# A two-layer graph kernel: the transposes of h move from TensorE to VectorE and a trip through DRAM

## The diff under test

For the halves of batches 1 to 6 and the first half of batch 7 (13 halves), TensorE no longer transposes h. VectorE transposes h in 32 x 32 blocks (two instructions per half) into `hb`, the SyncE queue sends `hb` to DRAM in four DMAs of 128 KB each, waits for them, and fetches it back in two of 256 KB into the buffer that held h; ScalarE and VectorE then make `ht_hi` and `ht_lo` from there. The two roundings of a half stand at positions 1 and 2 of one step (10 for the first half, 2 for the second), the transposes and the send at steps 8 and 0. The rest of the table shifts accordingly: `v` of the first half now starts at position 3 of step 10 and `z` of the second half at position 3 of step 2. The row loads of steps 7 and 15 are issued in steps 8 and 0, behind the fetch. In the prologue TensorE no longer turns the row sums (VectorE takes them from the diagonal of the summed bank), the weight products have fewer one-column matmuls, ScalarE makes the hi parts of the weights, and the lists of all engines up to the first step are reordered.

```diff
@@ -20,17 +21,19 @@
 
 
 
-SIDE = {(6, 1): ("y", 1, 0), (6, 3): ("y", 1, 1), (8, 1): ("h", 1, 0), (8, 3): ("h", 1, 1),
-        (9, 3): ("v", 1, 0), (10, 3): ("v", 1, 1), (11, 2): ("z", 1, 0), (12, 1): ("z", 1, 1),
-        (12, 3): ("v", 1, 2), (13, 2): ("v", 1, 3), (14, 1): ("y", 1, 2), (14, 3): ("y", 1, 3),
-        (0, 1): ("h", 0, 2), (0, 3): ("h", 0, 3), (1, 3): ("z", 0, 2), (2, 2): ("z", 0, 3),
-        (3, 1): ("v", 0, 4), (4, 1): ("v", 0, 5), (4, 3): ("v", 0, 6), (5, 2): ("v", 0, 7)}
-
-
-FIRST = {(0, 1): None, (0, 3): None, (1, 1): ("h", 0, 2), (1, 3): ("h", 0, 3), (2, 2): ("z", 0, 2),
-         (3, 1): ("z", 0, 3), (3, 3): ("v", 0, 4), (4, 1): None, (4, 2): ("v", 0, 5), (4, 3): None,
-         (5, 1): ("v", 0, 6), (5, 2): None, (5, 3): ("v", 0, 7), (6, 1): None, (6, 2): ("y", 1, 0)}
-LAST = {(1, 3): None, (2, 1): ("z", 0, 2), (2, 2): None, (3, 1): ("z", 0, 3), (3, 3): ("v", 0, 4)}
+
+
+SIDE = {(6, 2): ("y", 1, 0), (6, 3): ("y", 1, 1), (10, 1): ("h", 1, 0), (10, 2): ("h", 1, 1),
+        (10, 3): ("v", 1, 0), (11, 2): ("v", 1, 1), (12, 1): ("z", 1, 0), (12, 3): ("z", 1, 1),
+        (13, 2): ("v", 1, 2), (14, 1): ("y", 1, 2), (14, 3): ("y", 1, 3), (15, 2): ("v", 1, 3),
+        (2, 1): ("h", 0, 2), (2, 2): ("h", 0, 3), (2, 3): ("z", 0, 2), (3, 1): ("z", 0, 3),
+        (3, 3): ("v", 0, 4), (4, 2): ("v", 0, 5), (5, 1): ("v", 0, 6), (5, 3): ("v", 0, 7)}
+
+
+FIRST = {(1, 1): ("h", 0, 2), (1, 3): ("h", 0, 3), (2, 1): None, (2, 2): ("z", 0, 2), (2, 3): None}
+LAST = {(0, 1): ("h", 0, 2), (0, 3): ("h", 0, 3), (2, 1): ("z", 0, 2), (2, 2): None, (2, 3): None,
+        (4, 1): ("v", 0, 5), (4, 2): None, (4, 3): ("v", 0, 6), (5, 1): None, (5, 2): ("v", 0, 7),
+        (5, 3): None}
 
 
 
...
@@ -94,6 +97,11 @@
         rinv0 = sb("rinv0", [P, QT])
 
         h1 = sb("h1", [P, QT, C])
+
+
+        hb = sb("hb", [P, C // R, QT, R])
+        htf = h1.rearrange("p q c -> p (q c)").rearrange("p (k x) -> p k x", k=CH)
+        ht_dram = nc.dram_tensor("ht_dram", [C, Q], F32).ap()
         ht_hi = sb("ht_hi", [P, CH, N], F32R)
         ht_lo = sb("ht_lo", [P, CH, N], F32R)
         z_hi = sb("z_hi", [P, CH, N], F32R)
...
@@ -242,8 +257,21 @@
         def planned(table, first, b, t):
             return first[t] if b == 0 and t in first else table.get(t)
 
+        def by_pe(a, c):
+            return a == 0 or a == B - 1 and c == 1
+
+        def moved(a, c):
+
+            return NC * (a - 1) + c
+
         def weight_buf(b, t):
             return t % 4 if b == B - 1 else t % 2
+
+        def by_tile(cols):
+            return cols.rearrange("p (k g r) -> p k g r", k=QT, g=G)
+
+        def by_group(cols):
+            return cols.rearrange("p (g k r) -> p k g r", g=G, k=QT)
 
         def half(tile, j):
 
@@ -289,10 +317,25 @@
                 if 2 * a + c >= HALVES:
                     sp.wait_ge(stored, (2 * a + c - HALVES + 1) * LOAD)
                 elif a == 2:
-                    sp.wait_ge(setup_pe, 1)
+                    sp.wait_ge(setup_pe, 2)
                     sp.wait_ge(w_ready, 1)
                 for g in (0, 2, 1, 3):
                     sp.dma_start(xs[R * g:R * g + R, s:s + QT], x_v[a, c, g]).then_inc(x_got[c], 16)
+
+            def send_h(a, c):
+                sp.wait_ge(hb_ready, 2 * moved(a, c) + 2)
+                for k in range(CH):
+                    sp.wait_ge(htf_in[k], 16 * moved(a, c))
+                for g in range(G):
+                    sp.dma_start(ht_dram.rearrange("(e l) (g x) -> g l e x", l=R, g=G)[g],
+                                 hb[R * g:R * g + R].rearrange("l e k x -> l e (k x)")).then_inc(hb_out, 16)
+
+            def fetch_h(a, c):
+                sp.wait_ge(hb_out, LOAD * (moved(a, c) + 1))
+                if moved(a, c) > 0:
+                    sp.wait_ge(ht_lo_ready, nth(4, a, 2 * c - 1))
+                for k in range(CH):
+                    sp.dma_start(htf[:, k], ht_dram[P * k:P * k + P]).then_inc(htf_in[k], 16)
 
             def store(a, c):
                 s = x_tile(a, QT * c)
...
@@ -325,9 +368,9 @@
             load_nat(0, 4)
             load_nat(0, 5)
             load_x(1, 0)
-            load_rows(4)
             load_x(1, 1)
             load_nat(0, 6)
+            load_rows(4)
             load_nat(0, 7)
             load_rows(5)
             load_nat(1, 0)
@@ -337,8 +380,15 @@
 
             for b in range(B):
                 for t in range(TILES):
-                    if t % 4 == 3 and 4 * b + t // 4 + 7 < 4 * B:
+                    if t in (3, 11) and 4 * b + t // 4 + 7 < 4 * B:
                         load_rows(4 * b + t // 4 + 7)
+
+                    a, c = (b, 1) if t == 0 else (b + 1, 0)
+                    if t in (0, 8) and a < B and not by_pe(a, c):
+                        send_h(a, c)
+                        fetch_h(a, c)
+                    if t in (0, 8) and b + t > 0 and 4 * b + t // 4 + 6 < 4 * B:
+                        load_rows(4 * b + t // 4 + 6)
                     if t == 0 and b + 2 < B:
                         load_x(b + 2, 0)
                     if t == 2 and b > 0:
...
@@ -526,7 +574,7 @@
             def h1_relu(a, n):
                 act.wait_ge(ln1_ready, nth(4, a, n))
                 if n % 2 == 0:
-                    act.wait_ge(ht_done, nth(4, a, n - 1))
+                    act.wait_ge(ht_lo_ready, nth(4, a, n - 1))
                 for k in range(2):
                     act.activation(h1[:, 2 * (n % 2) + k], xs[:, x_tile(a, 2 * n + k)], ACT.Relu,
                                    bias=nmr1[:, n % 2, k:k + 1],
@@ -538,9 +586,13 @@
                 kind, a, n = side
                 bank = side_bank(*side)
                 cols = slice(Q * (n // 2), Q * (n // 2) + Q)
-                if kind == "h":
-                    act.wait_ge(ht_done, nth(4, a, n))
+                if kind == "h" and by_pe(a, n // 2):
+                    act.wait_ge(ht_done, n + 1 if a == 0 else n + 3)
                     act.activation(ht_hi[:, n % 2, cols], bank, ACT.Copy).then_inc(ht_hi_ready, 1)
+                elif kind == "h":
+                    act.wait_ge(htf_in[n % 2], 16 * (moved(a, n // 2) + 1))
+                    act.activation(by_tile(ht_hi[:, n % 2, cols]), by_group(htf[:, n % 2]),
+                                   ACT.Copy).then_inc(ht_hi_ready, 1)
...
@@ -572,40 +624,45 @@
             for n in range(4, KT):
                 h0_relu(0, n)
                 adj_hi(n)
+            act.wait_ge(weights_in, 4 * 16)
+            act.activation(w_hi[:, :, :], w_f, ACT.Copy).then_inc(w_hi_ready, 1)
             g_split(0, 0)
-            act.wait_ge(sums_done, 1)
-            act.activation(sums[:, :], bank_s[:, :], ACT.Copy).then_inc(sums_ready, 1)
-            for n in range(8, 12):
-                adj_hi(n)
+            adj_hi(8)
+            act.wait_ge(setup_pe, 1)
+            act.activation(m_hi[:, :, :], att[:, 0:CH, 0:C], ACT.Copy).then_inc(products_hi, 1)
+            adj_hi(9)
+            act.wait_ge(setup_pe, 2)
+            act.activation(wv_hi[:, :, 0:C], att[:, CH:2 * CH, 0:C], ACT.Copy).then_inc(products_hi, 1)
...
+
+                k = slice(2 * (n % 2), 2 * (n % 2) + 2)
+                dve.wait_ge(h1_ready, nth(KT, a, 2 * n + 1))
+                dve.wait_ge(hb_out, LOAD * moved(a, n // 2))
+                dve.transpose(hb.rearrange("p e k x -> p k e x")[:, k],
+                              h1[:, k].rearrange("p k (e x) -> p k e x", x=R)).then_inc(hb_ready, 1)
 
             def layer0_end(a, n):
 
...
@@ -753,6 +816,10 @@
                 cols = slice(Q * (n // 2), Q * (n // 2) + Q)
                 if kind == "y":
                     layer0_end(a, n)
+                elif kind == "h" and not by_pe(a, n // 2):
+                    dve.wait_ge(ht_hi_ready, nth(4, a, n))
+                    dve.tensor_tensor(by_tile(ht_lo[:, n % 2, cols]), by_group(htf[:, n % 2]),
+                                      by_tile(ht_hi[:, n % 2, cols]), ALU.subtract).then_inc(ht_lo_ready, 1)
...
-                    dve.wait_ge(weights_ready, 1)
+            def take_sums():
+
+                dve.wait_ge(sums_done, 1)
+                dve.tensor_tensor(pf[:, 0].rearrange("p (k m) -> p k m", k=QT),
+                                  bank_s[:, :].rearrange("p (k m) -> p k m", k=QT),
+                                  ident[:, None, :].to_broadcast([P, QT, P]), ALU.mult).then_inc(sums_read, 1)
+                dve.wait_ge(sums_read, 1)
+                link(dve.tensor_reduce(rsum[:, 0:QT], pf[:, 0].rearrange("p (k m) -> p k m", k=QT),
+                                       AXIS, ALU.add))
+
+            def rest_of_m():
+                dve.wait_ge(products_hi, 1)
+                dve.tensor_tensor(m_lo[:, :, :], att[:, 0:CH, 0:C], m_hi[:, :, :], ALU.subtract)
+
+            def rest_of_wv():
+                dve.wait_ge(products_hi, 2)
+                dve.tensor_tensor(wv_lo[:, :, 0:C], att[:, CH:2 * CH, 0:C], wv_hi[:, :, 0:C], ALU.subtract)
+                dve.wait_ge(setup_pe, 2)
```

(142 more changed lines are left out.)

38 lines of the change are left out of this document (12 added, 26 removed).

## The program it belongs to

```python
# x: (8, 1024, 256); adj: (8, 1024, 1024); all weights 256 x 256, float32
h = relu(layernorm(x))
x = x + (adj @ (h @ W + b)) / adj.sum(-1, keepdims=True)      # layer 0
h = relu(layernorm(x))
query, keyt, value = h @ Wq.T + bq, h @ Wk.T + bk, h @ Wv.T + bv
weight = adj * exp(query @ keyt.T)                             # layer 1
weight = weight / weight.sum(-1, keepdims=True)
x = x + weight @ value
```

## Baseline

| what | before |
|---|---|
| median of 3 runs | 721.27 us |
| the profiled execution | 719.66 us, its span 717.9 us |
| PE busy | 704.6 us (98%) |
| DVE busy | 452.7 us (63%) |
| ACT busy | 474.4 us (66%) |
| POOL busy | 461.1 us (64%) |
| PE share of the chain of waits | 89% |
| PE's waits that the trace names | 7.6 us at its start, then 1.0, 0.3 and 0.2 us |
| DMA, out to DRAM, 128 KB each, issue to landing | 2.3 us |
| DMA, rows of the adjacency, 256 KB each, issue to landing | 4.7 us |
| one 86 us stretch, 186 to 272 us (one batch) | PE busy 85.96 us, DVE 56.34, ACT 59.63; DMA share 0.49 |

### Profiler output for the unedited kernel

The page is one execution under the profiler, slowest core; times in us unless marked ns, Lnnn a source line. Parts: engine busy times, 40 slices in busy tenths (PEclk is TensorE's granted clock), DMA queues, the critical chain, the costliest instruction groups (busy, mean ns, idle before and its releaser), DMA issues.

```text
span 717.9 us, 12533 instructions
## 1 busy us (share of the span) xinstructions
PE 704.6 (98%) x4248; PEld 626.7 (87%) x4248; DVE 452.7 (63%) x1132; ACT 474.4 (66%) x862; POOL 461.1 (64%) x429
## 2 busy tenths in 40 slices
PE   5999999999999999999999999999999999999998
PEld 5887898989889898888988889898898989888897
DVE  6787566766766566675766756666566755735433
ACT  5577767677676667676676776767777576745443
POOL 5777768566765766667665766766667565653433
PEclk9899999999999999999999999999999999999999
DMA  9994654256551665434662455524645245200101
GB/s 205 263 250 106 146 147 126 52 132 177 136 129 31 148 147 147 118 78 116 153 183 61 118 126 145 143 59 118 173 136 138 53 99 138 72 18 1 29 11 50
DMA packets 99711, 83.93 MB, mean 117 GB/s; under 512 B 8768, under 2 KB 91968, under 8 KB 99648
## 3 DMA queue, kind: packets, MB, share of 16 engines
q1 hardware_dynamic: 98464, 82.35, 46.1%
q10 hardware_dynamic: 1184, 0.79, 0.4%
HBM read 74.71 MB, written 8.39 MB: 116 GB/s over the span
## 4 chain that ended last, share of the span: by engine, by line
PE 89%; DVE 1%; ACT 1%; issue 0%; POOL 0%; DVEq 0%
PE att L912 8%; PE att L910 8%; PE att L911 8%; PE agg L910 8%; PE agg L911 8%; PE agg L912 8%; PE bank_s L910 7%; PE bank_s L911 7%; PE bank_s L912 7%; PE bank_t L910 6%; PE bank_t L912 6%; PE bank_t L911 6%; PE bank_t L1098 2%; ACT h L531 0%; DVE xs L732 0%
## 5 line engine op out<-in xcount | busy, mean ns | idle before, releaser
L465 POOL TENSOR_TENSOR lo<-pf,hi 128x512 fp32r<-128x512 f32 x128 | 165.8, 1295 | 184.8 <-ACT hi L631 184.7
L396 POOL TENSOR_TENSOR lo<-a_t,hi 128x512 fp32r<-128x512 f32 x124 | 160.2, 1293 | 10.8 <-ACT hi L504 9.6
L886 DVE TENSOR_TENSOR pf<-bank_s,a_t 128x512 f32<-128x512 f32 x118 | 81.4, 690 | 104.6 <-ACT bank_s L618 104.0
L912 PE MATMUL att<-v_hi,lo 128*128 128x258 f32 x512 | 144.4, 282 | 0.0
L910 PE MATMUL att<-v_hi,hi 128*128 128x258 f32 x512 | 144.2, 282 | 0.0
L911 PE MATMUL att<-v_lo,hi 128*128 128x256 f32 x512 | 144.1, 281 | 0.0
L618 ACT ACTIVATE bank_s<-bank_s,gk 128x512 f32<-128x512 f32 x118 | 77.9, 660 | 87.8 <-PE bank_s L912 86.6
L631 ACT ACTIVATE hi<-pf 128x512 fp32r<-128x512 f32 x128 | 80.8, 631 | 65.2 <-DVE pf L886 61.5
L911 PEld LDWEIGHTS att<-v_lo,hi 128*128 128x128 f32 x512 | 96.5, 188 | 4.2
L910 PEld LDWEIGHTS att<-v_hi,hi 128*128 128x128 f32 x512 | 96.3, 188 | 4.3
L912 PEld LDWEIGHTS att<-v_hi,lo 128*128 128x128 f32 x512 | 96.7, 189 | 0.0
(11 more groups left out here) (180 smaller groups left out, 1466.9 us busy)
## 6 DMA issues: line engine op xcount, KB each, us to landing
rows<-in_adj_dram SPq DMA_DIRECT2D x124, 256.0 KB, 4.7
nat<-in_adj_dram SPq DMA_DIRECT2D x240, 128.0 KB, 2.7
xs<-in_x_dram SPq DMA_DIRECT2D x60, 128.0 KB, 4.2
out_dram<-xs SPq DMA_DIRECT2D x60, 128.0 KB, 2.3
rows<-in_adj_dram SPq DMA_DIRECT2D x6, 128.0 KB, 3.8
xs<-in_x_dram SPq DMA_DIRECT2D x4, 64.0 KB, 2.7
xs<-in_x_dram ACTq DMA_DIRECT2D x4, 64.0 KB, 3.2
rows<-in_adj_dram ACTq DMA_DIRECT2D x2, 128.0 KB, 3.8
```

The lines of the kernel that those rows point to most:

```text
L396: pool.tensor_tensor(lo[:, adj_buf(n)], a_t[:, n % RING], hi[:, adj_buf(n)], ALU.subtract).then_inc(a_lo_ready, 1)
L465: pool.tensor_tensor(lo[:, w], pf[:, t % 2], hi[:, w], ALU.subtract).then_inc(p_lo_ready, 1)
L886: dve.tensor_tensor(pf[:, t % 2], score_bank(b, t), a_t[:, (TILES * b + t) % RING], ALU.mult).then_inc(p_ready, 1)
L912: return pe.matmul(dst, l_lo, r_hi, start=False, stop=stop)
```

## Timing with the edit

Change in run time: +3.7%.

The changed kernel takes 747.91 us (median of 4 runs, 746.03 to 748.19) against 720.94 us before (4 runs): a ratio of 1.0371, 95% interval 1.0356 to 1.0386, so 27 us or 3.7% slower. The profiled execution has a span of 746.2 us against 717.9.

What follows compares the result with a forecast made beforehand. TensorE, busy 98% of the span, was taken to bound the kernel, so only its work and waits count: 721.3 - 11.4 - 1.2 - 4 + 12.9 + 6.3 = 723.9 us; predicted 724 us, range 713 to 731.

Steps and rivals of the forecast that it cites:

- The side: Whole kernel: slower by over 0.3%, chance 0.47; faster by over 0.3% had 0.35, within 0.3% had 0.18.
- the mechanism: Steps 10 and 2: h's second rounding stands behind the adjacency tile's rounding, and the product needing it follows in the same step.
- the term for TensorE's waits in steps 10 and 2: Added idle TensorE before products needing rounded h: 12.9 us in step 10 and 6.3 us in step 2.
- The gain from the transposes: Loop: 26 groups of four transposes at 0.44 us removed, 11.4 us, plus about 1.2 us of waits for h.
- The wait in step 10: Position 3 of step 10: operand there at about 205.7 us, TensorE at 203.90; 1.8 us idle, 7 times, 12.9 us.
- The waits in step 2: z product needs the late part only for its second half; about 1.05 us, 6 times, 6.3 us.
- The prologue: Before the loop: row-sum turning, some one-column matmuls and perhaps part of a lower-clock stretch go; 4 us saved in all.
- The trip through DRAM: Send (2.3 us to land), fetch (4.7 us) and issues should just fit in two steps of 5.3 us; free unless delaying TensorE.

## Review

### Why the prediction was wrong

The prediction was 724 us, 3 us slower than before, with a range to 731; the kernel took 747.9 us, 27 us slower. The side was the likeliest of the prediction, with 0.47, and the mechanism was named. What failed is the term for TensorE's waits in steps 10 and 2, put at 19.2 us in all (12.9 and 6.3; its own 1.8 us seven times are 12.6). Worked out from the distances of TensorE's starts, as an estimate, these waits cost about 17.5 and 14.4 us, a wait in step 1 that nobody forecast 3.6 us, and stretches of reduced clock behind the waits 6 us, for which the sum had nothing: 41.5 us. Against them stand 13 us of transposes and their waits (predicted 12.6) and 1.8 us of the prologue (predicted 4). 41.5 - 14.8 = 26.7 us, and 27.0 were measured.

**The main cause.** TensorE, which sets the pace, now waits in every batch for the rounded parts of h. ScalarE's second rounding of h stands behind the adjacency's rounding in its fixed list, VectorE's lo parts behind the adjacency's transpose in its own, and the product that needs them stands in the same step of TensorE's. By the traces 24.1 us of TensorE's time are such waits, in 19 places, where there were none. In one batch everything that TensorE lost against its pace is 5.8 us after the change, against 2.0 us that the transposes and their waits had cost, and the batch grew by 3.76 us (85.95 to 89.71), so nothing is left in it for the block transposes on VectorE or the added traffic. Six batch lengths between the first and the last of these waits in step 10 (117.57 and 661.33 us) add up to 543.8 us, against 515.8 before between the value products in step 10 (117.94 and 633.78 us): 28 of the 28.3 us by which the span grew. With the product alone moved 1.4 us of work later, the wait fell by 1.3 us to 1.0 us and the kernel to 735.0 us; with both roundings moved ahead in the lists it fell to 0.4 us, but the kernel only to 744.2 us, because the adjacency's transpose now came late and the next products waited.

**The gain from the transposes (predicted 11.4 us, and 1.2 us of waits)** was right: 104 transposes at 0.44 us a group of four, 2.0 us a batch with the waits in front of them. It was not enough.

**The wait in step 10 (predicted 1.8 us, 7 times)** was 2.33 us by the trace, and 2.5 to 2.6 us against TensorE's pace, six times, and 1.67 us once. The estimate took ScalarE's times from the kernel before, where the adjacency rounding starts 4.0 us after the scores of the step (203.73 against 199.73 us). But the change takes more from TensorE than from ScalarE: from the exponential of step 9 to that of step 10 ScalarE's distance fell from 5.00 to 4.72 us (the rounding of a value product moved away), while TensorE's distance between the scores of these steps fell from 5.00 to 4.17 us. So ScalarE falls behind: its row sum began 0.64 us before the scores of step 10, and begins 0.09 us after them now; the exponential started 1.65 us after them, and starts at 2.11 us. That is 0.45 us. Most of the rest is the lo parts on VectorE: reading PSUM one took 0.68 us, and reading two operands from SBUF the pair took 2.28 us, because the first of the two took 1.68 us beside a GpSimd instruction and held up the second. With the pair made to read only one operand from SBUF, its instructions took 0.65 and 0.69 us and the wait fell by 0.3 us.

**The waits in step 2 (predicted 1.05 us, 6 times)** came to 2.1 us against the pace (0.92, 0.84 and 0.34), and 2.4 us with the slower start of the matmul after each. The prediction held that the product needs the late part only for its second half. But its first half waits too, 0.76 us by the trace: the first lo part, 0.72 us long, starts at 251.69 us, when VectorE is through with the adjacency's transpose, and TensorE is there at about 251.63. The wait at the second half has a clash of VectorE and GpSimd in it: the second lo part took about 1.1 us instead of the 0.7 us assumed, in all six batches. With both lo parts moved ahead of the transpose the pair took 3.15 us beside two GpSimd instructions, and these two waits stayed at 0.7 us each.

**A wait that was not forecast.** In step 1 TensorE needs the output bank that VectorE empties. Counted from the scores of step 0, VectorE begins to do so 0.6 us earlier than before, but TensorE, freed of two transpose groups, gets there 1.0 us earlier and waits (0.21 us by the trace, 0.6 us against its pace with the restart). Part of what was taken off TensorE turned into a wait.

**The clock was not in the sum.** Behind four of the waits in step 10 TensorE was granted 0.57 of its clock on average over 4 us, most of them at its lower level of 1.2 GHz: 512-column matmuls started 0.43 us apart instead of 0.23. Such batches are 1.5 us longer, 6 us in all. With the waits cut from 2.33 to 1.00 us they were all gone, with 2.03 us one of the four was left.

**The prologue (predicted 4 us)** gave 1.8 us, by a run with the new prologue alone (718.97 against 720.74 us, ratio 0.997 to 0.999). The reduced clock, worth 3.4 us, did go, and the turning of the row sums too, but TensorE's named waits after its start grew from 1.0 to 4.9 us.

**The trip through DRAM was rightly held to be free.** Without its DMAs the kernel took 746.85 us and had the same 24.1 us of waits; the fetched data lay ready 1.8 to 4.9 us before ScalarE read them.

**What stays open.** Whether some order of all four lists makes the change a gain was not found. With the roundings ahead of the adjacency's work the kernel took 744.2 us, and with the value products later as well 761.5 us: there the lo part of the first value product, which must free the bank for the second, stood behind the displaced transpose of the adjacency, for a new wait of 2.96 us in each of six batches. What the block transposes and the moved row loads cost was not tested alone; the sum over one batch leaves no room for them. Without any wait a batch would need, as an estimate, 5.8 us less than it does, 83.9 us; that is a bound and no run reached it. Why equal waits of 2.33 us are followed by a low-clock stretch in four batches and not in the others was not settled either.

### What to carry to other kernels

Where engines work down fixed lists, the place of an instruction in the list is part of its latency: write down for every moved operand when its last producer ends in its own list, after all that stands ahead of it, and when the consumer gets there, and put at least that distance between them in the table. Taking work off the engine that sets the pace also brings it earlier to every operand, so the times of its suppliers can't be taken over from the trace of the kernel before. When the source of a VectorE operation moves from PSUM to SBUF, price it beside GpSimd's instructions and not by its old duration.

### What the runs showed of the hardware

In these traces a VectorE operation with two SBUF inputs is held up by a GpSimd instruction that runs at the same time. In the changed kernel the 26 lo parts of this kind took 0.65 to 1.68 us for the same 128 x 512 elements; with one input from PSUM, tried for 14 of them, they took 0.65 to 0.69 us, beside GpSimd too. By the Trainium skill, "SBUF — State Buffer", section "Who interferes with whom" and its summary of rules, VectorE with two SBUF inputs and a GpSimd instruction that reads SBUF exclude each other for a whole instruction, and the second one blocks. The trace agrees: 2.28 us for a pair beside one GpSimd instruction of 1.26 us that began first, and 3.15 us for a pair beside two of them. Where VectorE began first, in step 2 at 251.69 us, its lo part took 0.72 us, and GpSimd's instruction that began at 251.80 took 1.76 us instead of its usual 1.3. The timeline shows the whole of it as busy time of the engine that is held up.

A wait costs more than its idle time. After 2.33 us of idle TensorE the distance of starts was 2.62 us instead of 0.12, and the next one 0.22 instead of 0.12: 2.6 us lost for 2.33 shown.

TensorE's granted clock fell behind four of six waits of 2.33 us, to 0.57 over the next 4 us, and not behind the one of 1.67 us or any of 1.00 us. Without the trip, with the same six waits, it fell behind three of them; with six waits of 2.03 us behind one. With six waits of 2.96 us, in the run with the roundings ahead and the value products later, it fell at every one, and the mean granted clock of the whole kernel was 0.982, against 0.991 in the changed kernel and 0.994 in the one before.
